# Thirty more unread matmuls at the end of the attention stage of a fused attention and expert block

## What was changed

In steps 67 to 72, three `keep_going` calls are issued at the start of the step, ahead of the output projection where there is one, and in steps 67 to 70 three more ahead of the means of squares. Before the first of them TensorE waits until v and the auxiliary columns of tile 63, the last, have been copied out of `bank_v`, into which `keep_going` writes. Each call is one 128x128 by 128x128 matmul of the identity in 32 bits, whose result nobody reads. That makes 30 calls. The 30 calls before the expert stage stay.

```diff
@@ -921,6 +921,12 @@
                 if i == 0:
                     v_means()
+                if i == NT + 3:
+                    past(pe, v_copied, NT - 1)
+                    past(pe, aux_copied, NT - 1)
+                if NT + 3 <= i <= NT + 8:
+                    for _ in range(3):
+                        keep_going()
                 if live(i - 8):
                     out_project(i - 8)
                 if live(i - 6):
@@ -937,6 +943,9 @@
                     bias_row()
+                if NT + 3 <= i <= NT + 6:
+                    for _ in range(3):
+                        keep_going()
                 if live(i - 6):
                     mean_squares(i - 6)
```

## The program it belongs to

```python
h = layernorm(x)
q, k = rotary(h @ Wq), rotary(h @ Wk)        # 16 heads of 16 per token
v = h @ Wv                                   # 8 heads of 32
a = softmax(q1 k1) v - lam * softmax(q2 k2) v    # over the heads of one token
a = a * rsqrt(mean(a * a) + eps) * ln_w + ln_b
x = x + (a * (1 - LAMBDA_INIT)) @ Wo
h = layernorm(x)
weights, idx = top_k(softmax(h @ w_gate), 2)
# each expert holds 1,024 slots; later tokens of a full expert are dropped
exp_x = scatter(h, by=(expert, position))
y = (silu(exp_x @ c_fc[:, :384]) * (exp_x @ c_fc[:, 384:])) @ c_proj
out = x + gather(y) * weights
```

## The kernel as it stood

| | |
|---|---|
| median of 3 runs | 682.57 us |
| time of the profiled execution | 683.2 us |
| span of the profiled execution | 681.1 us |
| TensorE busy | 642.8 us (94%) |
| VectorE busy | 527.3 us (77%) |
| ScalarE busy | 490.9 us (72%) |
| GpSimd busy | 512.1 us (75%) |

### Profiler output for the unedited kernel

The page is one execution under the profiler, slowest core; times in us unless marked ns, Lnnn a source line. Parts: engine busy times, 40 slices in busy tenths (PEclk is TensorE's granted clock), DMA queues, the critical chain, the costliest instruction groups (busy, mean ns, idle before and its releaser), DMA issues. The chain is left out here.

```text
span 681.1 us, 13126 instructions
## 1 busy us (share of the span) xinstructions
PE 642.8 (94%) x3750; PEld 523.0 (77%) x3750; DVE 527.3 (77%) x1181; ACT 490.9 (72%) x1703; POOL 512.1 (75%) x300
## 2 busy tenths in 40 slices
PE   8799999999999999999999998299999999999992
PEld 5478778777777777777877876188898898889882
DVE  4999999999999999999999997424465446465440
ACT  2689988998998998998998999425555456465541
POOL 4666699989989889889989988716567576675553
PEclk9999999999999999999999999689999999999997
DMA  6991132222232231120111001134565664764443
GB/s 194 342 359 65 48 101 75 79 102 72 80 103 72 79 103 70 56 73 32 33 32 33 3 30 33 33 96 117 79 155 116 108 144 82 159 140 70 65 54 38
DMA packets 57886, 63.46 MB, mean 93 GB/s; under 512 B 7497, under 2 KB 53678, under 8 KB 57824
## 3 DMA queue, kind: packets, MB, share of 16 engines
q1 hardware_dynamic: 42176, 45.39, 20.6%
q0 software_dynamic: 15360, 17.08, 14.3%
q10 hardware_dynamic: 288, 0.27, 0.1%
HBM read 27.57 MB, written 43.78 MB: 105 GB/s over the span
## 5 line engine op out<-in xcount | busy, mean ns | idle before, releaser
L236 POOL TENSOR_TENSOR v_prod<-w_att,v_sb 128x2048 f32<-128x2048 f32 x62 | 233.5, 3766 | 27.5 <-DVE w_att L1134 21.7
L464 POOL DMA_INDIRECT slot_table<-rows,g_slot x128 | 130.3, 1018 | 31.5 <-issue 30.3
L1094 DVE TENSOR_TENSOR qk_prod<-bank_qk,k_sb 128x2048 f32<-128x2048 f32 x64 | 146.0, 2281 | 1.9 <-ACT k_sb L539 1.9
L490 POOL DMA_INDIRECT out_dram<-y_sb,e_tok x64 | 99.5, 1554 | 63.1 <-ACT y_sb L747 44.9
L1101 DVE TENSOR_REDUCE bank_s<-qk_prod 128x128 f32<-128x2048 f32 x64 | 146.4, 2288 | 0.1
L874 PE MATMUL bank_a<-ident,v_prod 128*128 128x128 f32 x1024 | 122.3, 273 | 2.7 <-POOL v_prod L236 2.6
L874 PEld LDWEIGHTS bank_a<-ident,v_prod 128*128 128x128 f32 x1024 | 115.6, 141 | 10.5 <-POOL v_prod L236 3.2
L851 PE MATMUL bank_qk<-wqkv,xT 128*128 128x512 f32 x256 | 121.7, 598 | 0.1
L851 PEld LDWEIGHTS bank_qk<-wqkv,xT 128*128 128x128 f32 x256 | 47.3, 189 | 34.7 <-issue 30.6
L862 PE MATMUL bank_v<-wqkv,xT 128*128 128x265 f32 x256 | 67.9, 388 | 1.9 <-ACT v_sb L575 1.9
L897 PE MATMUL bank_wo<-wo_s,aT_n 128*128 128x265 f32 x256 | 68.0, 387 | 0.2 <-DVE aT_n L1142 0.2
(11 more groups left out here) (208 smaller groups left out, 1446.4 us busy)
## 6 DMA issues: line engine op xcount, KB each, us to landing
slot_table<-fill SPq DMA_DIRECT2D x8, 1056.0 KB, 13.2
out_dram<-x_ring SPq DMA_DIRECT2D x16, 512.0 KB
xe<-slot_table SPq DMA_DIRECT2D x15, 528.0 KB, 3.7
x_ring<-in_L_attn_x_dram SPq DMA_DIRECT2D x15, 512.0 KB, 3.8
w<-in_L_ffn_c_fc_dram SPq DMA_DIRECT2D x8, 768.0 KB, 5.4
w<-in_L_ffn_c_proj_dram SPq DMA_DIRECT2D x8, 384.0 KB, 6.6
slot_table<-rows,g_slot POOLq DMA_INDIRECT x128, 2.5
out_dram<-fill SPq DMA_DIRECT2D x1, 1024.0 KB, 12.5
```

The lines of the kernel that those rows point to most:

```text
L236: eng.tensor_tensor(v_prod[b][:, :, :].rearrange("p m (n e) -> p m n e", n=H), w_att[b][:, :, :].rearrange("p n m -> p m n").unsqueeze(3). ...
L464: pool.indirect_dma_start(out=table, out_offset=bass.IndirectOffsetOnAxis(ap=g_slot[g % SLOT_BUFS][:, j, k:k + 1], axis=0), in_=rows[:, r, ...
L490: pool.indirect_dma_start(out=out, out_offset=bass.IndirectOffsetOnAxis(ap=e_tok[n % 2][:, k:k + 1], axis=0), in_=y_sb[n % 2][:, k, :], in ...
L1094: nc.vector.tensor_tensor(qk_prod[b][:, :].rearrange("p (n m f) -> p n m f", n=H, m=H), q4, k4, ALU.mult).then_inc(qk_multiplied, 1)
```

## On the chip

Run time stayed within half a per cent, up by 0.19%.

The kernel with the change took 683.72 us (median of 25 runs), the one before 682.61 us (median of 25 runs beside them); the ratio is 1.0019, with a 95% interval of 1.0012 to 1.0027. So it is 1.1 us slower, a small loss but clear of noise. The profiled execution took 684.19 us for a span of 682.1 us.

The account below looks back on a forecast made before the run. GpSimd's queue of scatters, one each 1.28 us, was taken to end the attention stage, not TensorE. With zero expected path loss, little gain and on average 0.4 us for a worse scatter meeting, it predicted 682.9 us, range 682.0 to 684.1.

Parts of the forecast that it names:

- TensorE's delay of 4 us: End of the attention stage: TensorE's last projection comes about 4 us later, with zero expected loss on the path.
- the slack of 5.3 us: Weights and slots of tiles 60 and 61 ready at 429.4 us, their first scatter at 434.68; absorbs about 3.5 us delay.
- The loss in step 67: Step 67: the first added call waits for tile 63's copy of v; about 1.2 us lost on TensorE.
- A call: One added unread matmul on TensorE at full clock: about 0.21 us, estimated from the head sums; three cost 0.64 us.
- the clock falls anyhow: After the calls end near 432 us, TensorE is nearly idle until 441; clock falls, 30 old calls take about 9.9 us.
- The moved VectorE operation: Long VectorE operation beside the scatter at 434.68 moves about 4 us; a worse meeting costs up to 1 us, average 0.4.
- The way to the slower side: TensorE's delay exceeds 5.3 us, GpSimd starves, plus a worse meeting: 684.5 us; slower by over 0.2% had chance 0.20.

## Afterwards

### Why the prediction was right

The forecast was 682.9 us, with no change beyond 0.2% the likeliest; measured were 683.72 us, 1.1 us (0.16%) up on the 682.61 us before. The way in which the time rose was forecast, its size was not: 0.3 us were expected, a third of what was measured, and the range held with 0.4 us to spare.

The main cause of the 1.1 us is a meeting of two engines, moved by the change. VectorE's subtraction of the first expert's weights started at 433.48 us in the kernel before, just behind the start of a GpSimd scatter, and delayed the next scatter to 1.41 us in place of 0.97. The unread matmuls put it at 437.52 us, just ahead of a scatter, which took 2.38 us. The last scatter started 1.07 us later. The expert stage begins with transposes that stand behind 30 unread matmuls, and these wait for the scatters of tile 61: they started 1.08 us later, were 0.27 us shorter, and the transposes came 0.81 us later, each counted from GpSimd's last product of v. Moving the subtraction alone in the kernel before, by 1 us and with none of the new matmuls, gave a scatter of 2.35 us and 683.70 us (682.72 before, beside it). Moving it in the change so that it started 0.17 us behind a scatter brought the longest scatter down to 1.50 us and the last one 0.88 us forward. Holding it back until the scatters had landed made the two kernels equal in their traces (last scatter 36.48 and 36.56 us after GpSimd's last product of v) and left 0.46 us of the 1.1 us between their medians (681.88 and 682.34); where these come from is open.

Point by point:

- TensorE's delay of 4 us, and that it is absorbed: the last projection came 4.2 us later, the weights of tiles 60 and 61 3.6 us later (forecast 3.5), and the slack of 5.3 us held, with 1.8 us left; GpSimd had only issue gaps. The slack was counted 0.9 us too long, though. In an execution of the change with an extra ScalarE cast the weights came 5.0 us later than before (434.86 against 429.21, the offset of 0.67 taken off), and GpSimd already waited 0.45 us: the scatter started 0.94 us after they were ready, so that much lead is to be taken off. The loss in step 67 alone was put at 1.2 us; the head sums started 2.1 us and the means of squares 1.5 us later. Too small, but it changed nothing. A call is 0.22 us by the prediction's own row (1.76 us for 16 records, two per call), not 0.21; three took 0.66 to 0.78 us.
- That the clock falls anyhow and the old matmuls still take about 9.9 us: it stayed full about 4 us longer, fell to half before they began, and they took 9.60 us. Keeping TensorE's clock up in a stretch in which it has 0.34 us of work in 5 us bought nothing.
- The moved VectorE operation, up to 1 us and on average 0.4: this is the term that was mis-sized, with its mechanism right. It measured 0.97 us. An average was put where the phase was nearly the worst, and the average itself was low. The delayed scatters ended 0.84 to 0.85 us behind the subtraction's first instruction, which takes 1.76 us; so one that starts within the first 1.28 us of it loses 0.4 to 1.6 us, 1.0 in the mean, and the kernel before with 0.44 us lay near the mildest (an estimate from these rows: 0.6 us more on average, 1.2 at most).
- The way to the slower side, that GpSimd starves: it did not happen in the change's profiled execution. It did in one execution of the change with an extra ScalarE cast, when the granted clock fell to 1.2 GHz in the 1.67 us of idle time that the wait for v makes. GpSimd then waited 0.45 us, a scatter was stalled to 2.36 us as well, and that execution took 685.39 us. The prediction had looked at the clock only behind 430 us and not in step 67, where the change makes a new idle time.

The Trainium skill, page "SBUF — State Buffer", section "SBUF: two separate sides", says that VectorE and GpSimd share a pair of memory ports as an exclusive lock: whoever starts first has it for the whole instruction and the other is blocked, and a VectorE instruction with two inputs in SBUF contends only with a GpSimd operation that reads SBUF. The stalls here have half of that form. The scatter that began 0.23 us into the subtraction ended 0.85 us behind its first instruction (440.13 against 437.52 + 1.76 us), about the 0.97 us that an undisturbed one takes. But VectorE was not held up in turn: the subtraction took 2.62 or 2.63 us whether a scatter had started 0.08 or 0.17 us ahead of it or none was under way. The same page, section "Who interferes with whom", repeats the rule for two inputs, and says of `tensor_tensor`, the operation of this subtraction, that a probe did not see it stall DMAs, from which it infers that the writing of descriptors is not blocked. This case's traces disagree with that remark, since 0.97 became 2.38, 2.35 and 2.36 us beside just such an operation, and the measurement decides; they fit the rule for two inputs if what is blocked is the scatter's reading of its slots from SBUF, which no run here shows.

### What to carry to other kernels

When a delayed engine has slack, ask next what other work moves with it and what this work meets: here 4 us of delay did not reach the scatters by themselves, and 0.4 us of phase against a periodic queue cost the last scatter 0.9 us. A long VectorE operation with two inputs, like this subtraction, is best kept away from a queue of GpSimd's indirect DMAs on the critical path; one wait that put it behind them was worth 0.8 us on the kernel before, 0.4 of it seen in its scatters. And matmuls that keep the clock up are worth only what real work runs at that clock behind them; the wait that makes them safe can itself open the idle time in which the clock falls.

### What the runs showed of the hardware

- A scatter (GpSimd's indirect DMA) that starts during the subtraction ends 0.84 or 0.85 us behind the end of its first instruction, in all five cases traced; so how long it is stalled depends on where in that instruction it starts: 2.38, 2.35 and 2.36 us for starts 0.23, 0.26 and 0.24 us into it, 1.50 us at 1.11 and 1.41 us at 1.20 us, while scatters that started 0.08 and 0.17 us ahead of the operation took 0.97 us. The second instruction (0.95 us) ran beside the end of the scatter and did not hold it up further.
- The 30 old matmuls took 8.36 to 9.88 us in the eight traces, all begun at half clock; the clock came back after about 3.8 us of them in the kernel before with the subtraction held (8.76 us in all) and about 6.1 us in the kernel before (9.87 us). The page "TensorE: Matmul & The Clock Gate" of the Trainium skill, section "What's actually happening", says that the activity window runs free and does not restart with the kernel; such a spread agrees with that.
- The same idle time of 1.67 us in step 67 left the clock full in three profiled executions (the change, the change with the subtraction held, and one with an extra ScalarE cast of 384 columns) and let it fall in a fourth, of the same kernel as the third.
